# Transposes of x1 and the gate projection ahead of the product with v, in a retention and mixture-of-experts layer

## The edit

On TensorE the block that transposes x1 of m3 and the block of m0's gate projection are moved from behind m1's product with v and state's product to ahead of them. Both keep their waits, and no other engine's program changes.

```diff
@@ -418,6 +418,18 @@
                     need(pe, s["count_done"], m0.n - 3)
                     weights_ready(m0, 0)
                     project(ps_qk[:, :], m0, 0).then_inc(s["qk_done"], 1)
+                if m3.live:
+                    pe.wait_ge(s["x1_done"], m3.n + 1)
+                    pe.wait_ge(s["z_done"], m3.n + 1)
+                    need(pe, s["logit_out"], m3.n)
+                    for k in range(KD):
+                        o = pe.transpose(ps_y[:, P * k:P * k + P], x1[:, m3.par, P * k:P * k + P], ident)
+                    o.then_inc(s["xt_done"], 1)
+                if m0.live:
+                    need(pe, s["gate_done"], m0.n)
+                    need(pe, s["probs_done"], m0.n)
+                    weights_ready(m0, 2)
+                    project(ps_g, m0, 2 * D + VD).then_inc(s["g_done"], 1)
                 if m1.live:
 
                     need(pe, s["normed_done"], m1.n)
@@ -435,18 +447,6 @@
                             o = pe.matmul(ps_o[:, 256 * g:256 * g + 256], q_fade[:, m1.par, g, :], state[:, m1.par, g, :],
                                           start=False, stop=g == 1, skip_group_check=True)
                     o.then_inc(s["o_done"], 1)
-                if m3.live:
-                    pe.wait_ge(s["x1_done"], m3.n + 1)
-                    pe.wait_ge(s["z_done"], m3.n + 1)
-                    need(pe, s["logit_out"], m3.n)
-                    for k in range(KD):
-                        o = pe.transpose(ps_y[:, P * k:P * k + P], x1[:, m3.par, P * k:P * k + P], ident)
-                    o.then_inc(s["xt_done"], 1)
-                if m0.live:
-                    need(pe, s["gate_done"], m0.n)
-                    need(pe, s["probs_done"], m0.n)
-                    weights_ready(m0, 2)
-                    project(ps_g, m0, 2 * D + VD).then_inc(s["g_done"], 1)
                 if m3.live:
 
                     pe.wait_ge(s["x1t_out"], m3.n + 1)
```

## The computation

```python
qkv = x @ w_qkv.T                       # q 256, k 256, v 512 columns
q, k = xpos(q, k)                       # rotated, 8 heads of 32
retention = einsum('bhtd,bhsd->bhts', q, k) * scale * dm     # dm: decay ** (t - s), causal
out = einsum('bhts,bhsv->bhtv', retention, v)                # 8 heads of 64
normed = (out - mean(out)) / sqrt(var(out) + EPS)            # for each head
y = (silu(x @ w_gated.T) * normed) @ w_proj.T
x1 = layernorm(x + y)
logits = x1 @ ffn_gate_w.T              # 8 experts, the best two taken
eo = relu(tokens_of_expert @ fc1_w.T + fc1_b) @ fc2_w.T + fc2_b   # at most 1024 tokens an expert
result = layernorm(x1 + weighted sum of each token's two rows of eo)
```

## Baseline

| | before |
|---|---|
| time, median of 3 runs (lowest to highest) | 876.0 us (875.66 to 876.78) |
| the profiled execution: its time / its span | 877.33 us / 875.2 us |
| mean granted clock of TensorE, share of full speed | 0.939 |
| TensorE matmul busy | 751.5 us (86%), x5410 |
| VectorE busy | 555.9 us (64%) |
| GpSimd busy | 547.8 us (63%) |
| ScalarE busy | 340.8 us (39%) |
| TensorE busy in 160 to 240 us, steady part of phase one | 74.76 of 80 us, clock 1.00 |

### Profiler output for the unedited kernel

The page is one execution under the profiler, slowest core; times in us unless marked ns, Lnnn a source line. Parts: engine busy times, 40 slices in busy tenths (PEclk is TensorE's granted clock), DMA queues, the critical chain, the costliest instruction groups (busy, mean ns, idle before and its releaser), DMA issues. The chain is left out here.

```text
span 875.2 us, 16853 instructions
## 1 busy us (share of the span) xinstructions
PE 751.5 (86%) x5410; PEld 659.7 (75%) x5410; DVE 555.9 (64%) x1385; ACT 340.8 (39%) x703; POOL 547.8 (63%) x638
## 2 busy tenths in 40 slices
PE   4799699989898999996207999999999999999970
PEld 3587588878787887875106999999999999999870
DVE  7367477777777777775234757575757566664461
ACT  4243334444444444442022434343434333344392
POOL 3446466676666667764323676767767676767676
PEclk9799899999999999997557999999999999999985
DMA  7314212222212222210032323435253434322742
GB/s 234 118 35 76 86 49 51 48 48 47 39 47 36 48 48 48 37 32 26 12 91 109 117 53 73 121 49 139 43 134 46 138 48 138 49 46 47 223 191 83
DMA packets 46930, 67.91 MB, mean 78 GB/s; under 512 B 7710, under 2 KB 38174, under 8 KB 44704
## 3 DMA queue, kind: packets, MB, share of 16 engines
q1 hardware_dynamic: 32928, 49.40, 19.4%
q0 software_dynamic: 13952, 17.88, 11.7%
HBM read 45.05 MB, written 22.23 MB: 77 GB/s over the span
## 5 line engine op out<-in xcount | busy, mean ns | idle before, releaser
L936 ACT ACTIVATE hidden<-ps_h,b_all 128x512 f32<-128x512 f32 x128 | 88.0, 687 | 182.7 <-PE ps_h L987 154.0
L985 PE MATMUL ps_out<-w_hi,h_hi 128*128 128x256 f32 x512 | 145.1, 283 | 0.9 <-DVE h_lo L1072 0.9
L987 PE MATMUL ps_out<-w_hi,h_lo 128*128 128x256 f32 x512 | 145.5, 284 | 0.0
L986 PE MATMUL ps_out<-w_lo,h_hi 128*128 128x256 f32 x512 | 145.3, 284 | 0.0
L1219 POOL DMA_INDIRECT acc_rows<-rows_out,acc_at_u x56 | 94.8, 1694 | 46.1 <-POOL rows_out L1216 38.1
L1070 DVE CAST h_hi<-hidden 128x512 fp32r<-128x512 f32 x112 | 54.8, 489 | 105.4 <-ACT hidden L936 104.9
L1072 DVE TENSOR_TENSOR h_lo<-hidden,h_hi 128x512 fp32r<-128x512 f32 x128 | 91.9, 718 | 27.7 <-ACT hidden L936 23.8
L985 PE MATMUL ps_h<-xg_hi,w_hi 128*128 128x512 f32 x256 | 104.4, 408 | 5.1 <-ACT hidden L936 4.4
L1216 POOL TENSOR_SCALAR rows_out<-rows_out,share_u 128x256 f32<-128x256 f32 x56 | 85.7, 1531 | 29.7 <-DVE rows_out L1178 29.7
L985 PEld LDWEIGHTS ps_out<-w_hi,h_hi 128*128 128x128 f32 x512 | 98.2, 192 | 7.2 <-DVE h_lo L1072 1.9
L986 PE MATMUL ps_h<-xg_lo,w_hi 128*128 128x512 f32 x256 | 102.5, 400 | 0.0
(11 more groups left out here) (173 smaller groups left out, 1804.4 us busy)
## 6 DMA issues: line engine op xcount, KB each, us to landing
landing<-in_w1T SPq DMA_DIRECT2D x8, 1024.0 KB, 4.9
landing<-in_w SPq DMA_DIRECT2D x8, 1024.0 KB, 6.9
xt_raw<-in_xT SPq DMA_DIRECT2D x32, 128.0 KB, 5.7
x_tok<-in_xk SPq DMA_DIRECT2D x32, 128.0 KB, 5.6
acc_rows<-x SPq DMA_DIRECT2D x32, 128.0 KB, 1.8
x_rows<-x SPq DMA_DIRECT2D x32, 128.0 KB, 5.3
acc_all<-acc_rows SPq DMA_DIRECT2D x8, 512.0 KB, 8.5
out<-acc_all SPq DMA_DIRECT2D x8, 512.0 KB, 2.6
```

What stands on the lines that cost most here:

```text
L936: act.activation(hidden[:, k % 2, :], ps_h[k % 2][:, :], ACT.Relu, bias=bias).then_inc(s["relu_done"], 1)
L985: pe.matmul(out_, a_hi, b_hi, start=first, stop=False, skip_group_check=True)
L986: pe.matmul(out_, a_hi, b_lo, start=False, stop=False, skip_group_check=True)
L987: return pe.matmul(out_, a_lo, b_hi, start=False, stop=last, skip_group_check=True)
```

## Measured

The edit cost 12.4% of the run time.

| | after |
|---|---|
| time, median of 4 runs (lowest to highest) | 985.19 us (982.47 to 987.41) |
| ratio to the kernel before, 95% interval | 1.1243 [1.1213, 1.1274] |
| the profiled execution: its time / its span | 985.83 us / 983.7 us |
| mean granted clock of TensorE | 0.919 |

The kernel became slower by 109 us. The page of the changed kernel, TensorE alone: the same 5410 matmuls, a lower share of the span, and somewhat more busy time.

What follows compares the result with a forecast made beforehand. TensorE was taken to set the pace in phase one. Logits later by about 2.85 us in each of 30 steps made 85 us, so 876 + 85 = 961 us, between 938 and 985.

Steps and rivals of the forecast that it cites:

- TensorE would idle in front of x1: Phase one, TensorE: it would idle until 226.4 for x1, where it waited until 224.57 before; the gate projection still ends at 228.1.
- The sum of 2.85 us a step: Phase one: 3.1 us later logits, or 2.6 to 3.1 in three steps of four; about 2.85 in 30 steps, 85 us.
- the wait for square and copy ahead of the logits: TensorE waits for ScalarE's square (0.60) and copy of the transposed x1 (0.38), some 1.2 us with gaps, on the path.
- a little would come back on VectorE: VectorE: its rotations are done early and no longer hold up the sums of the square; a little gain, no size given.
- The clock: TensorE: more idle time may also cost clock, on top of the 961 us; no size given.
- The way to the other side: If early x1 let the gate projection only fill TensorE's wait for the state's update: 24 us gained, 852 us; faster 0.03.

## Looking back

### Why the prediction was right, and where it was not

The main cause: the change put the wait for ScalarE's x1 ahead of the product with v, and so state copies, x1, transposes and gate projection into the loop that joins one tile to the next. That loop goes from the product with v over the square on ScalarE, its sums, their root, normed, z and the probabilities on VectorE and GpSimd, in VectorE's strict order, to VectorE's reading of the state's update, which frees the bank for the next product with v. In a step of the trace the product with v starts 3.64 us after that reading, where it had started 0.10 us after it. Two kernels with TensorE kept busy during the wait for x1, so that the clock stayed, size it: with the transposes alone ahead 921 us, with both blocks ahead 960, against 876 before. The rest, from 960 to the measured 985.2, is lost clock.

- **That TensorE would idle in front of x1, and the product with v come behind the gate projection,** came true: the wait is 2.4 us a step in the mean, with ScalarE still at the state copies (1.26 us) when TensorE is free, and the product with v starts 3.5 us later behind the state's update, as the rows of before gave it (224.57 to 228.11). Making x1 ahead of those copies, with TensorE's order unchanged, took the time from 985 to 929 us.
- **The sum of 2.85 us a step, 85 us in all,** had the right size for the waiting, in part by luck: with the clock kept, four steps went from 47.0 to 58.6 us, 2.9 each, and the kernel took 959.6 us, 83 above before. The sum ran along TensorE, from the end of the gate projection over the product with v (1.9 us) and a wait ahead of the logits (1.2). The loop's terms are others: the product with v starts 3.44 us later in the mean of the four steps, and 0.53 come back between it and z.
- **That the wait for square and copy ahead of the logits, 1.2 us, lies on the path** was wrong, and it was a term of the sum. The wait exists (1.0 us), but with the copy moved ahead of the square, which removes it, the kernel took 991 us and not some 36 less: TensorE only waited longer for x1, 3.48 us where it had been 2.69, and steps at full clock kept their length (15.28 us for a sequence's last, against 15.29 with the wait in place and the clock kept). From the square on the loop runs over VectorE and GpSimd (ssum, root, normed, gated), and z is taken by VectorE at 238.86 although TensorE has it ready some 0.3 us before.
- **That a little would come back on VectorE,** for which the sum had no term, came true. From the square to normed it was 1.0 us in a sequence's first step (4.72 to 3.71), 0.36 in the second and next to nothing in the other two, 0.34 in the mean. That is too little to make up for the wrong term of 1.2 us.
- **The clock** was named as a cost on top but given no term, and it is the one that was missing: 25.6 us. In two steps of four the clock fell during the wait or behind it, in one step of the trace so that the gate projection ran at 0.43 us a matmul and not 0.23, and such a step became 1.6 us longer. This put the measured 985.2 us at the very edge of the forecast range, 938 to 985.
- **The way to the other side** (the gate projection only filling TensorE's wait) did not come about, not even with the gate projection alone ahead, where x1 does not hinder it: 885.5 us, 9 more than before.

The two moves are not additive: gate projection alone 9 us, transposes alone 63 with the clock they lose, both 109. The gate projection, nearly free where it stands in a wait, costs almost its full length once it stands behind the wait for x1: 38.5 us over 30 steps, 1.3 us of the 1.4 that its six matmuls take at 0.23 us each.

### What to carry to other kernels

Before moving an instruction that waits to the front of an engine's program, find the loop that joins one tile to the next and see which operation the move delays: here it was the product with v, whose result the square, its sums and normed wait for, with the rest of VectorE's work behind them. A wait in a profile is not yet a cost; ask what the engine would do with the time, and whether it would only wait for the same thing a little further on. When waits of TensorE grow to some microseconds a step, give the clock a term of its own in the sum: read what the matmuls behind such a wait take at the lower level and count how often.

### What the runs showed of the hardware

TensorE's granted clock fell around waits for x1 of 2.7 us in steps of some 15 us: in the stretch behind one of them it was 0.55, near the lower of its two levels, and matmuls of 512 columns followed each other at 0.43 us, against 0.23 in the stretch before. It hit the same two steps of four in most sequences, although the wait in the step between was as long (2.69 us against 2.77); why that one mostly escaped is open. Filling the wait with idle matmuls held the clock at 1.00 and made the kernel 25.6 us faster (985.2 to 959.6) while it did more work.

The Trainium skill, on the page "TensorE: Matmul & The Clock Gate", Part 1, calls the throttled clock the default state and says that activity releases it; the filler's 25.6 us agree. The same part of this page of the Trainium skill gives 426.7 ns from start to start for 512 columns at the lower level and 215.7 ns at the higher: the first agrees with 0.43 us here, the second lies under the 0.23 us of this trace, and for this kernel the trace decides.
